# Two-layer feature interaction with an MLP: second-layer products moved around the tile change, ScalarE copies moved ahead of squares, VectorE splits in pieces

## What was changed

The first 22 fields of z2 leave the slots: 12 stand ahead of the next tile's stage 0 transposes, 5 between these and the first two sums, 5 behind the sums. The other 17 are spread over slots 0 to 5 with three each. The MLP of the tile moves one or two slots forward. ScalarE's first three copies of x1 stand ahead of the square of their slot instead of behind it. VectorE's splits and G parts, which stood in slots 4, 8 and 10, are cut into pieces in slots 2 to 13. Nothing is computed in another way.

```diff
+Z2_TURN, Z2_SUM, Z2_SLOT = 12, 17, 22
@@ -309,15 +311,13 @@
                         read_late(t, 2)
                     if s == 11:
                         read_late(t, 3)
+                    if s in (18, 20, 22):
+                        copy_xk(b + (s - 18) // 2)
                     if s + AHEAD < SLOTS:
                         square(first + s + AHEAD)
-                    if s == 18:
-                        copy_xk(b)
                     if s == 20:
                         turned_hi(b)
-                        copy_xk(b + 1)
                     if s == 22:
-                        copy_xk(b + 2)
                         turned_hi(b + 1)
                         copy_g(b, 1)
                 copy_g(b, 3)
@@ split_stage1, as the other splits and parts_for_g @@
-            def split_stage1(t):
+            def split_stage1(t, i):
...
+                if i == 0:
+                    dve.wait_ge(split_step, done)
+                    if t > 0:
+                        dve.wait_ge(ring_full, turn_entry(t - 1, 2) + 1)
+                    nc.vector.tensor_copy(split1_q[:, :, :, lo:lo + NPR].bitcast(F32R), prod_q).then_inc(split_step, 1)
+                if i == 1:
+                    dve.wait_ge(rows1[t], 16 * N1)
+                    nc.vector.tensor_copy(split1_q[:, :, :, 0:N1].bitcast(F32R), e[:, :, :, F0:F1]).then_inc(split_step, 1)
+                    dve.wait_ge(split_step, done + 1)
+                    nc.vector.tensor_tensor(split1_q[:, :, :, lo:lo + NPR], prod_q, split1_q[:, :, :, lo:lo + NPR],
+                                            ALU.subtract)
+                if i == 2:
+                    dve.wait_ge(split_step, done + 2)
+                    nc.vector.tensor_tensor(split1_q[:, :, :, N1:2 * N1], e[:, :, :, F0:F1], split1_q[:, :, :, 0:N1],
+                                            ALU.subtract).then_inc(split_step, 1)
...
@@ -488,15 +503,19 @@
                 for s in range(SLOTS):
                     if s + 1 < SLOTS:
                         low(first + s + 1)
+                    if s == 2:
+                        split_stage1(t, 0)
                     if s == 4:
-                        split_stage1(t)
+                        split_stage1(t, 1)
+                        split_stage1(t, 2)
                     if s == 5:
                         read_late(t, 2)
-                    if s == 8:
-                        parts_for_g(t, 0, F1, 0)
-                    if s == 10:
-                        split_stage2(t)
-                        parts_for_g(t, F1, M, 2)
+                    if s in (6, 7):
+                        parts_for_g(t, s - 6)
+                    if s in (8, 9, 10):
+                        split_stage2(t, s - 8)
+                    if s in (12, 13):
+                        parts_for_g(t, s - 10)
                     if s == 11:
                         read_late(t, 3)
                     if s == 20:
@@ -505,13 +524,13 @@
                         if s == 0:
                             dve.wait_ge(mlp_in, 7 * 16)
                     else:
-                        if s == 8:
+                        if s == 6:
                             copy_z(t - 1)
-                        if s == 12:
+                        if s == 10:
                             relu1(t - 1)
-                        if s == 14:
+                        if s == 13:
                             relu2(t - 1)
-                        if s == 16:
+                        if s == 15:
                             copy_y(t - 1)
                     if s == 22:
                         turned_lo(b + 1)
@@ -669,10 +689,16 @@
             pe.wait_ge(w0_ready, 3)
             for t in range(TILES):
                 first, b = SLOTS * t, BLOCKS * t
+                if t > 0:
+                    make_z2(t - 1, 0, Z2_TURN)
                 turn_stage0(t, 0)
                 turn_stage0(t, 1)
+                if t > 0:
+                    make_z2(t - 1, Z2_TURN, Z2_SUM)
                 pair_sums(first)
                 pair_sums(first + 1)
+                if t > 0:
+                    make_z2(t - 1, Z2_SUM, Z2_SLOT)
                 for s in range(SLOTS):
                     if s + AHEAD < SLOTS:
                         pair_sums(first + s + AHEAD)
@@ -693,14 +719,14 @@
                         make_g(b, 3)
                     layer1(first + s)
                     if t > 0:
-                        if s < 8:
-                            make_z2(t - 1, 5 * s, min(5 * s + 5, M))
-                        if s in (10, 11):
-                            hidden1(t - 1, 2 * s - 20)
-                            hidden1(t - 1, 2 * s - 19)
-                        if s in (13, 14):
-                            hidden2(t - 1, s - 13)
-                        if s == 16:
+                        if s < 6:
+                            make_z2(t - 1, Z2_SLOT + 3 * s, min(Z2_SLOT + 3 * s + 3, M))
+                        if s in (8, 9):
+                            hidden1(t - 1, 2 * s - 16)
+                            hidden1(t - 1, 2 * s - 15)
+                        if s in (12, 13):
+                            hidden2(t - 1, s - 12)
+                        if s == 15:
                             make_y(t - 1)
                 make_g(b + 1, 0)
                 make_g(b + 1, 1)
```

More of the change, by code:

```diff
@@ L363, in _, with split_stage0 @@
             nc.vector.memset(xdiag[:, :, :, :].bitcast(F32), 0.0).then_inc(edges_set, 1)
-            def split_stage0(t):
+            def split_stage0(t, i):
                 done = SPLITS * t
                 e = emb_u[:, t, :, :, :]
[L368 to L382, removed]
@@ L384, in split_stage1 @@
-            def split_stage1(t):
+                if i == 0:
+                    dve.wait_ge(rows0[t], 16 * N0)
+                    if t == 0:
+                        dve.wait_ge(edges_set, 1)
+                    else:
+                        dve.wait_ge(ring_full, turn_entry(t - 1, 1) + 1)
+                    nc.vector.tensor_copy(split0_u[:, :, :, 0:N0].bitcast(F32R), e[:, :, :, 0:N0]).then_inc(split_step, 1)
+                if i == 1:
+                    if t > 0:
+                        dve.wait_ge(split_step, done)
+                    nc.vector.tensor_tensor(prod_u, e[:, :, :, 0:NPR], e[:, :, :, PR_STEP:PR_STEP + NPR],
+                                            ALU.mult).then_inc(split_step, 1)
@@ new lines, in split_stage0 @@
+                if i == 2:
+                    dve.wait_ge(split_step, done + 1)
+                    nc.vector.tensor_tensor(split0_u[:, :, :, N0:2 * N0], e[:, :, :, 0:N0], split0_u[:, :, :, 0:N0],
+                                            ALU.subtract).then_inc(split_step, 1)
+                if i == 3:
+                    dve.wait_ge(split_step, done + 2)
+                    nc.vector.tensor_copy(split0_u[:, :, :, PR_HI:PR_HI + NPR].bitcast(F32R), prod_u).then_inc(split_step, 1)
+            def split_stage1(t, i):
@@ L387, in split_stage1, with split_stage2 @@
                 lo = PR_LO - AT1
[L388 to L401, removed]
+                if i == 0:
+                    dve.wait_ge(split_step, done)
+                    if t > 0:
+                        dve.wait_ge(ring_full, turn_entry(t - 1, 2) + 1)
+                    nc.vector.tensor_copy(split1_q[:, :, :, lo:lo + NPR].bitcast(F32R), prod_q).then_inc(split_step, 1)
+                if i == 1:
+                    dve.wait_ge(rows1[t], 16 * N1)
+                    nc.vector.tensor_copy(split1_q[:, :, :, 0:N1].bitcast(F32R), e[:, :, :, F0:F1]).then_inc(split_step, 1)
+                    dve.wait_ge(split_step, done + 1)
+                    nc.vector.tensor_tensor(split1_q[:, :, :, lo:lo + NPR], prod_q, split1_q[:, :, :, lo:lo + NPR],
+                                            ALU.subtract)
+                if i == 2:
+                    dve.wait_ge(split_step, done + 2)
+                    nc.vector.tensor_tensor(split1_q[:, :, :, N1:2 * N1], e[:, :, :, F0:F1], split1_q[:, :, :, 0:N1],
+                                            ALU.subtract).then_inc(split_step, 1)
+            def split_stage2(t, i):
                 done = SPLITS * t + 7
@@ L404, in split_stage2 @@
                 hi2 = PR_HI2 - AT2
[L405 to L412, removed]
@@ L414, in parts_for_g @@
-            def parts_for_g(t, f, g, done):
-                e = emb_v[:, t, :, f:g]
[L416 to L420, removed]
+                if i == 0:
+                    if t > 0:
+                        dve.wait_ge(ring_full, turn_entry(t - 1, 3) + 1)
+                    nc.vector.tensor_copy(split2_q[:, :, :, hi2:hi2 + NPR].bitcast(F32R), prod_q).then_inc(split_step, 1)
@@ new lines, in split_stage2, with parts_for_g @@
+                if i == 1:
+                    dve.wait_ge(rows2[t], 16 * N2)
+                    nc.vector.tensor_copy(split2_q[:, :, :, 0:N2].bitcast(F32R), e[:, :, :, F1:M]).then_inc(split_step, 1)
+                if i == 2:
+                    dve.wait_ge(split_step, done + 2)
```

(19 more changed lines are left out.)

## What the kernel has to compute

```python
e = jnp.stack([tbl_f[ids[:, f]] for f in range(39)], axis=1)    # (512, 39, 16)
xk = e
outs = []
for W in (W0, W1):                    # W0: (39*39, 128), W1: (39*128, 128)
    Wr = W.reshape(39, xk.shape[1], 128)
    xk = jnp.einsum('bid,bjd,ijh->bhd', e, xk, Wr)
    outs.append(xk)
z = jnp.sum(jnp.concatenate(outs, axis=1), axis=-1)             # (512, 256)
h = jnp.concatenate([z, dense_ctx], axis=1)                     # (512, 272)
h = jnp.maximum(h @ W_top1 + b_top1, 0.0)                       # 512 wide
h = jnp.maximum(h @ W_top2 + b_top2, 0.0)                       # 256 wide
y = h @ W_top3                                                  # (512, 1)
```

## Where the time went without the edit

| what | before |
| --- | --- |
| device time, median of 3 runs | 282.84 us (282.11 to 283.65) |
| profiled execution | 283.19 us, span 281.4 us |
| mean granted TensorE clock | 0.964 |
| TensorE products, busy | 215.7 us (77%) |
| VectorE, ScalarE, GpSimd busy | 156.1, 144.9, 159.5 us |
| stretch 87 to 97 us (first tile change) | TensorE busy 6.43 of 10 us, granted clock 0.66 |
| stretch 148 to 158 us (second tile change) | TensorE busy 8.01 of 10 us, granted clock 0.83 |
| stretch 97 to 113 us (slots 1 to 8 of tile 1) | TensorE busy 15.36 of 16 us, granted clock 1.00 |
| slot 0 of tile 3, from its sum's start to the next one's (209.49 to 213.15 us) | 3.66 us |
| slot 1 of tile 3 (213.15 to 215.21 us) | 2.06 us |

### One profiled run, no edit

The page is one execution under the profiler, slowest core; times in us unless marked ns, Lnnn a source line. Parts: engine busy times, 40 slices in busy tenths (PEclk is TensorE's granted clock), DMA queues, the critical chain, the costliest instruction groups (busy, mean ns, idle before and its releaser), DMA issues. The chain is left out here.

```text
span 281.4 us, 3592 instructions
## 1 busy us (share of the span) xinstructions
PE 215.7 (77%) x1220; PEld 181.2 (64%) x1220; DVE 156.1 (55%) x281; ACT 144.9 (52%) x281; POOL 159.5 (57%) x162
## 2 busy tenths in 40 slices
PE   0300078769795899999877999998949999979994
PEld 0300056547595798776775987867939878759893
DVE  7567245594566254965574357655653568556102
ACT  1000056678863546677645465776554575685100
POOL 5777777777777777777777777777750000000000
PEclk9999999797999699999997999999998999999999
DMA  6770000035000000280010000730000003500000
GB/s 238 273 265 7 6 7 6 7 100 103 6 6 7 8 6 7 89 112 7 8 9 6 6 8 6 168 33 7 6 5 3 1 0 115 74 0 2 0 2 0
DMA packets 16595, 12.11 MB, mean 43 GB/s; under 512 B 11873, under 2 KB 15265, under 8 KB 16450
## 3 DMA queue, kind: packets, MB, share of 16 engines
q1 hardware_dynamic: 11154, 9.92, 13.4%
q0 software_dynamic: 4992, 1.29, 5.3%
q10 hardware_dynamic: 432, 0.68, 0.7%
HBM read 9.25 MB, written 2.62 MB: 42 GB/s over the span
## 5 line engine op out<-in xcount | busy, mean ns | idle before, releaser
L246 POOL DMA_INDIRECT emb<-in_tbl,idx x156 | 158.3, 1015 | 48.7 <-issue 47.2
L443 DVE TENSOR_TENSOR sq_lo<-squares,sq_hi 128x512 fp32r<-128x512 f32 x96 | 65.8, 689 | 59.8 <-ACT sq_hi L281 40.9
L278 ACT ACTIVATE squares<-ring 128x512 f32<-128x512 f32 x96 | 58.1, 606 | 43.7 <-PE ring L584 43.5
L281 ACT ACTIVATE sq_hi<-ring 128x512 fp32r<-128x512 f32 x96 | 58.0, 604 | 0.0
L584 PE MATMUL ring<-xt,sel 96*128 96x512 f32 (+1 forms) x96 | 45.0, 476 | 13.7 <-ACT sq_hi L281 9.7
L636 PEld LDWEIGHTS pair<-gs,w_sb 128*128 128x128 f32 x312 | 41.8, 205 | 3.2 <-issue 0.8
L636 PE MATMUL pair<-gs,w_sb 128*128 128x128 f32 x312 | 41.9, 288 | 0.6 <-ACT gs L298 0.6
L600 PE MATMUL acc<-sq_lo,w_hi 128*128 128x512 f32 x96 | 40.6, 423 | 1.4 <-DVE sq_lo L443 1.4
L597 PE MATMUL acc<-sq_hi,w_hi 128*128 128x512 f32 x96 | 41.6, 433 | 0.0
L598 PE MATMUL acc<-sq_hi,w_lo 128*128 128x512 f32 x96 | 40.2, 419 | 0.0
L584 PEld LDWEIGHTS ring<-xt,sel 96*128 96x128 f32 (+1 forms) x96 | 19.7, 209 | 21.8 <-ACT sq_hi L281 10.0
(11 more groups left out here) (75 smaller groups left out, 288.8 us busy)
## 6 DMA issues: line engine op xcount, KB each, us to landing
spill<-gparts SPq DMA_DIRECT2D x4, 640.0 KB, 2.9
xdiag<-spill SPq DMA_DIRECT2D x32, 80.0 KB, 3.3
emb<-in_tbl,idx POOLq DMA_INDIRECT x156, 2.4
w_sb<-in_w SPq DMA_DIRECT2D x1, 2496.0 KB, 9.4
wt_sb<-in_wt SPq DMA_DIRECT2D x2, 512.0 KB, 10.4
gs<-in_w_pairs SPq DMA_DIRECT2D x2, 448.0 KB, 5.5
gs<-in_sel ACTq DMA_DIRECT2D x1, 384.0 KB, 5.1
gs<-in_inc ACTq DMA_DIRECT2D x1, 213.0 KB, 6.3
```

Source lines behind the costliest of these rows:

```text
L246: pool.indirect_dma_start(out=emb[:, t, f * D:(f + 1) * D], out_offset=None, in_=tables[f], in_offset=bass.IndirectOffsetOnAxis(ap=idx[:, ...
L278: nc.scalar.activation(squares[:, g % NP, :], ring[:, q % RING, :], ACT.Square).then_inc(squared, 1)
L281: nc.scalar.activation(sq_hi[:, g % NS, :], ring[:, q % RING, :], ACT.Square).then_inc(sum_read, 1)
L443: nc.vector.tensor_tensor(sq_lo[:, g % NS, :], squares[:, g % NP, :], sq_hi[:, g % NS, :].bitcast(F32), ALU.subtract).then_inc(lo_ready, 1)
```

## A guess before measuring

TensorE was taken to bound the kernel where the change acts. Per tile change 3.0 + 1.0 + 0.9 - 0.9 - 0.4 = 3.6 us, three times 10.8, plus 0.6 in tile 0: 11.4 us, so 271.4 us, range 267.5 to 276.5.

## Measured

The edit saved 4.9% of the run time.

The changed kernel takes 269.32 us (median; 268.62 to 270.47) against 283.25 us for the kernel before beside it: ratio 0.9507, 95% interval 0.9442 to 0.9571, so 4.9% faster. The span of the profiled execution went from 281.4 to 268.1 us, the mean granted clock from 0.964 to 0.981.

What follows compares the result with a forecast made beforehand.

Steps and rivals of the forecast that it cites:

- z2 leaves the slots and delays the transposes: Each tile change: 22 fields take 4.6 us out of the slots; transposes come about 1.35 us later; 3.0 us are left.
- slot 5: Turn of stage 1 in each tile: with two fields of z2 fewer beside it, it costs 0.4 us.
- The clock: Slot 0 after each tile change: filled gaps keep the clock up and give back 1.5 us, counted as 1.0.
- ScalarE's copies of x1: Waits of 1.5 us a tile: copies ahead of squares gain 0.9 us, since first G products wait for the split.
- Slots 8 to 16: Wait behind slot 11 goes from 0.33 to 1.66 us; VectorE's shorter pieces give back 0.4; net minus 0.9 a tile.
- Tile 0: Its own gain is held to about 0.6 us by tile 1's 23rd gather and the split close behind it.
- The way to no gain that was named: Clock falls later over fuller slots; VectorE stalls each tile another 4 us; about 284 us (within 0.5% 0.02, slower 0.03).

## Looking back

### Why the prediction was right

The kernel takes 269.3 us against 283.2 for the kernel before beside it; 271.4 us was forecast, and the main cause is the one that was named: z2, the second layer's sum of 39 products a tile, moved out of the slots (the 24 steps of a tile) into the waits around the tile change. With that move alone the kernel took 272.6 us, ratio 0.9625, and a tile 54.83 us instead of 58.12; moving ScalarE's copies ahead of the squares as well brought 267.2 us and 53.68 us; VectorE's pieces together with the earlier MLP left the tile at 53.80 us and lengthened tile 0 by 1.1. Point by point:

- **z2 leaves the slots and delays the transposes: right.** Forecast were 4.6 us out of the slots and about 1.55 us of later first sums, 3.0 net. Slot 0's sum came 1.50 us later, and slots 1 to 4, with two fields of 0.21 us fewer in each, shrank from 8.20 to 6.42 us. That slot 5, where fields of the next stage are turned, would give 0.4 us of it back held too: the slot took 3.37 us with five fields and with three.
- **The clock: right in kind, counted too low.** Forecast was that filled waits would keep the clock up and shorten slot 0. Before, TensorE was busy 1.80 of the 5.55 us of the third tile change and ran slot 0 at a granted clock of 0.53; now it is at 1.00. I counted two thirds of 1.5 us, 1.0; it was all of it: slot 0 with the same work fell from 3.66 to 2.16 us when 22 products were merely added around each tile change, with z2 left in its slots, and that kernel took 282.2 us, no more than the one before. With the 22 products left out altogether the changed kernel took 273.1 us, slower than with them, with the clock at 0.53 for the 5.70 us of slots 0 and 1 in tile 3, which take 3.31 with them. The Trainium skill, TensorE: Matmul & The Clock Gate, section "What's actually happening", has the clock set by how busy TensorE has been of late; the added products, which compute nothing new and bring the granted clock from 0.53 to 1.00, agree.
- **ScalarE's copies of x1 (the first layer's output): right, a little low.** Forecast were 0.9 us a tile out of waits of 1.5, since the first products that make G (x1 times the spread embedding, what z2 reads) need the split of x1 and would wait for it in turn. They do, for 0.57 us, and the gain is 1.15 us.
- **Slots 8 to 16: the net was about right, by luck; the step was wrong.** I charged slot 11, bare of hidden-layer products, with 1.33 us, gave VectorE's pieces 0.4 back, and came to 0.9 us lost. The stretch did lose 1.08 us (15.60 to 16.68), in another way. With z2 moved and the old MLP and VectorE code it already took 16.45 us: TensorE arrives earlier and waits 1.37 us for VectorE, which makes the G parts there, instead of 0.45. This loss of 0.85 us I had not seen. The pieces then win 0.68 us, and the earlier MLP costs 0.93 in this stretch and 0.80 in the whole tile: with the MLP back in its old slots the stretch took 15.75 us, a tile 53.00 us and the kernel 266.9. The wait behind slot 11 is the forecast 1.66 us; but hidden-layer products are a cover for VectorE in slots 8 and 9 as well, so not all of it is lost.
- **Tile 0: the step was wrong.** I held its gain to 0.6 us because the 23rd gather of tile 1 ends late and the next split, which the transposes need, stands right behind it. The split did start late, at 86.01 us and after 0.25 us of waiting for a gather, but TensorE was at its twelve fields of z2 until the transposes at 89.14 us, so the split was hidden. Tile 0 gained 1.28 us. It would have gained more: the last G parts, moved to slots 12 and 13, go out to memory (the spill) at 64.32 us, and at 61.00 with VectorE's old code, and G waits 1.8 us for the transfers that bring them back spread out, which no kernel with the old G parts does. From its first sums to its last G product tile 0 took 47.20 us, and 46.06 without the pieces and the earlier MLP. This wait was not in the sum.
- **The size.** Forecast 11.4 us, measured 13.3 in the spans: about 0.7 more from tile 0, and over 0.7 us more in each of tiles 2 and 3, most of it from the clock and ScalarE's order. Tile 1 stayed 1 us below them, where the clock fell once more behind slot 11; in a second trace of the same kernel it did not, and slots 12 and 13 were 1.6 us shorter.
- **The way to no gain that was named came up in small.** It was a clock that falls later and stalls of TensorE for VectorE's low parts. The clock fell later in one trace, for those 1.6 us, and the stalls came with z2's move, as 1.37 us instead of 0.45, while the pieces with the old MLP made them shorter (0.26 us).

### What to carry to other kernels

Before work is moved into the waits of a busy engine, read the clock behind the waits as well as their length: here the waits cost 3.76 us (1.77, 1.05 and 0.94) and the low clock behind them another 1.5, and work put into them was free even when it was only repeated (282.2 us against 282.9). Work taken out of a stretch also uncovers what it hid: look for the engine that works through a block of its own there, and expect part of the gain to turn into a wait for it (here 0.85 us of some 4.2). An operation cut into later pieces delays what follows it in its chain; check every tile for it, as here only the first one waited, 1.8 us.

### What was unexpected about the hardware

No single wait of TensorE at the third tile change of the kernel before was longer than 1.77 us, and it did work between them, 1.80 us in 5.55; yet the granted clock fell to its lower level behind them. In slot 0 it was 0.50, 0.54 and 0.53 at the three tile changes. The Trainium skill, TensorE: Matmul & The Clock Gate, section "A second HAM failure mode: psum-queue depth-cycling", tells of a kernel in which short idle times between groups of matmuls were enough; these traces agree.

Leaving out work made the kernel slower: 273.1 us without 66 fields' products, 269.3 with them. And the changed kernel, with the same wait of 1.66 us ahead of slot 12 of tile 1, ran the next stretch at a granted clock of 0.57 in one execution and 1.00 in another; what decides it stays open.
